# Eight fewer slots in each bucket of a graph kernel's table of edge rows

### What is the reference?

```
h    = silu(concat([x[src], x[dst], edge_attr]) @ eW1 + eb1)      # 50000 edges x 128
m    = silu(h @ eW2 + eb2)
agg  = segment_sum(m, src, 50000)                                 # by source node
u    = silu(concat([x, agg]) @ nW1 + nb1)
out  = layernorm(x + (x + u @ nW2 + nb2))
```

### What does the change do?

The number of slots of a bucket goes from 128 to 120. The block of the table in DRAM shrinks with it, the fill writes 120 rows of 4,224 bytes for each block, the slot load reads 120 of them into 120 partitions, and the comparison and the sum take 120 partitions. The test that sends a kernel to the general path compares with 120. Nothing else is changed.

```diff
-SLOTS = P
+SLOTS = 120
...
         def slot_rows(b, n):
 
-            return table[b * BLOCK_ROWS:(b + n) * BLOCK_ROWS, :].rearrange("(k p b) c -> p k (b c)", p=P, b=BUCKETS_IN_BLOCK)
+            return table[b * BLOCK_ROWS:(b + n) * BLOCK_ROWS, :].rearrange("(k p b) c -> p k (b c)", p=SLOTS, b=BUCKETS_IN_BLOCK)
...
             def load_slots(b):
                 wait(sp, s_u_mm, b - SLOTS_IN + 1)
-                sp.dma_start(slots_in[b % SLOTS_IN].rearrange("p b c -> p (b c)"), slot_rows(b, 1)[:, 0, :]
+                sp.dma_start(slots_in[b % SLOTS_IN][0:SLOTS].rearrange("p b c -> p (b c)"), slot_rows(b, 1)[:, 0, :]
                              ).then_inc(s_slots_in[b % SLOTS_IN], 16)
...
-                    last = nc.tensor.matmul(u_bucket(b, k), slots_in[b % SLOTS_IN][:, k, 0:D],
-                                            owner[b % 3][:, k, :].rearrange("s (r p) -> s r p", r=NODE_ROWS),
+                    last = nc.tensor.matmul(u_bucket(b, k), slots_in[b % SLOTS_IN][0:SLOTS, k, 0:D],
+                                            owner[b % 3][0:SLOTS, k, :].rearrange("s (r p) -> s r p", r=NODE_ROWS),
                                             start=False, stop=True, skip_group_check=True)
...
-                act.dma_start(slot_rows(b, n), empty[:].unsqueeze(1).to_broadcast([P, n, BUCKETS_IN_BLOCK * ROW])
+                act.dma_start(slot_rows(b, n), empty[0:SLOTS, :].unsqueeze(1).to_broadcast([SLOTS, n, BUCKETS_IN_BLOCK * ROW])
                               ).then_inc(s_fill, 16)
...
-                ids = slots_in[b % SLOTS_IN][:, 0:buckets, D:D + 1]
-                V.tensor_tensor(owner[b % 3][:, 0:buckets, :], local_ids[:].unsqueeze(1).to_broadcast([P, buckets, BUCKET]),
-                                ids.to_broadcast([P, buckets, BUCKET]), ALU.is_equal).then_inc(s_owner, 1)
+                ids = slots_in[b % SLOTS_IN][0:SLOTS, 0:buckets, D:D + 1]
+                V.tensor_tensor(owner[b % 3][0:SLOTS, 0:buckets, :],
+                                local_ids[0:SLOTS, :].unsqueeze(1).to_broadcast([SLOTS, buckets, BUCKET]),
+                                ids.to_broadcast([SLOTS, buckets, BUCKET]), ALU.is_equal).then_inc(s_owner, 1)
```

### What does the profiler show before the change?

How to read it: one execution, slowest core, us unless ns; L and a number is a source line. 1 busy time by engine, 2 the same in 40 slices (tenths; PEclk the granted TensorE clock), 3 DMA queues, 4 the chain that set the end, 5 groups by cost and what they waited for, 6 DMA issues and landing times.

```text
span 1548.1 us, 21002 instructions
## 1 busy us (share of the span) xinstructions
PE 1150.9 (74%) x6237; PEld 816.3 (53%) x6237; DVE 783.0 (51%) x2880; ACT 463.3 (30%) x846; POOL 1045.8 (68%) x1268
## 2 busy tenths in 40 slices
PE   3802677788887878886888766668677789999895
PEld 3801344454554544554455444435344479888884
DVE  8941343444444434344354434335333458888885
ACT  0000111122222322222222221212222247777775
POOL 8877466566566565665656666666666648989896
PEclk9999788898999899998999988888888979999998
DMA  9998343555665656655666565556555169999994
GB/s 318 413 412 300 114 138 117 153 182 182 206 189 186 198 182 196 202 179 182 197 204 192 177 180 165 183 154 203 175 168 168 53 243 410 409 409 411 407 406 173
DMA packets 202524, 353.58 MB, mean 228 GB/s; under 512 B 25281, under 2 KB 108801, under 8 KB 202406
## 3 DMA queue, kind: packets, MB, share of 16 engines
q1 hardware_dynamic: 155782, 231.77, 44.2%
q0 software_dynamic: 25024, 52.10, 11.2%
q10 hardware_dynamic: 21600, 68.32, 11.2%
HBM read 225.81 MB, written 126.28 MB: 227 GB/s over the span
## 4 chain that ended last, share of the span: by engine, by line
another core or an unknown queue 32%; PE 29%; issue 14%; DVE 12%; POOL 7%; DMA 3%; ACT 2%; POOLq 0%; ACTq 0%; SPq 0%; DVEq 0%
PE psum L706 5%; PE psum L729 4%; PE psum L780 4%; PE psum L751 4%; PE psum L762 3%; POOL windows L662 3%; DMA ring<-table 3%; PE psum L753 3%; PE psum L795 2%; DVE work L952 2%; PE psum L737 2%; DVE work L1064 1%; POOL table L587 1%; DVE same L1070 1%
## 5 line engine op out<-in xcount | busy, mean ns | idle before, releaser
L587 POOL DMA_INDIRECT table<-qs,pos x391 | 383.2, 980 | 316.1 <-DVE qs L1098 213.6
L539 POOL DMA_INDIRECT ring<-x_d,idx_src x391 | 407.2, 1042 | 128.9 <-issue 118.8
L1055 DVE COPY work<-psum 128x512 f32<-128x512 f32 x98 | 67.7, 691 | 495.1 <-remote 328.3
L706 PE MATMUL psum<-work,windows 128*128 128x256 f32 (+1 forms) x980 | 207.1, 362 | 105.7 <-DVE work L1064 90.6
L706 PEld LDWEIGHTS psum<-work,windows 128*128 128x128 f32 x980 | 180.0, 205 | 189.0 <-issue 170.0
L729 PE MATMUL psum<-xT_in,w_self 128*128 128x320 f32 x314 | 132.6, 508 | 124.0 <-ACT u_out L832 94.8
L780 PE MATMUL psum<-work,ring 128*128 128x80 f32 x1250 | 157.9, 281 | 26.7 <-DVE work L1120 21.9
L780 PEld LDWEIGHTS psum<-work,ring 128*128 128x128 f32 x1250 | 149.6, 196 | 35.9 <-issue 19.5
L838 ACT ACTIVATE work<-psum,b_e 128x512 f32<-128x512 f32 x98 | 67.4, 687 | 286.4 <-remote 171.0
L751 PE MATMUL psum<-work,w_src 128*128 128x512 f32 x196 | 122.4, 709 | 38.5 <-DVE work L1055 38.5
L762 PE MATMUL psum<-work,w_e 128*128 128x512 f32 x196 | 123.0, 715 | 20.1 <-ACT work L838 17.3
(11 more groups left out here) (137 smaller groups left out, 1634.9 us busy)
## 6 DMA issues: line engine op xcount, KB each, us to landing
ring<-table SPq DMA_DIRECT2D x79, 528.0 KB, 10.5
table<-empty ACTq DMA_DIRECT2D x9, 4224.0 KB
edge_rows<-edges_dram SPq DMA_DIRECT2D x98, 384.0 KB
windows<-x_wide_d SPq DMA_DIRECT2D x98, 320.0 KB
xT_in<-xT_d SPq DMA_DIRECT2D x78, 320.0 KB
out<-windows ACTq DMA_DIRECT2D x78, 320.0 KB, 6.2
u_dram<-u_out SPq DMA_DIRECT2D x64, 320.0 KB
own_x<-x_d SPq DMA_DIRECT2D x48, 320.0 KB, 7.9
```

The source lines that it names most:

```text
L539: pool.indirect_dma_start(rows, None, x[:, :], bass.IndirectOffsetOnAxis(ap=idx[:, g * TILES + t:g * TILES + t + 1], axis=0)).then_inc(don ...
L587: pool.indirect_dma_start(table[:, :], bass.IndirectOffsetOnAxis(ap=pos[:, g * TILES + t:g * TILES + t + 1], axis=0), q[g % Q][:, t, :], None,
L706: last = nc.tensor.matmul(p_dst[:, tiles], window[g % WINDOWS][:, j, :], pick[g % 2][:, places], start=j == 1, stop=j == 4, skip_group_che ...
```

### How fast was the old version?

| | |
|---|---|
| time, median of 3 | 1554.37 us |
| time, lowest to highest | 1549.43 to 1554.57 us |
| time of the profiled execution | 1549.58 us |
| span of the profiled execution | 1548.1 us |
| PE busy | 1150.9 us (74%) |
| GpSimd (POOL) busy | 1045.8 us (68%) |
| DVE busy | 783.0 us (51%) |
| ACT busy | 463.3 us (30%) |
| DMA | 353.58 MB, mean 228 GB/s |
| slot loads | 79 of 528.0 KB, median 10.5 us from issue to landing |

### What was expected?

The prediction took DMA to bound the fill and the node part; 0 us for the fill, 0 for the sums and 0 to -6.5 for the loads, likeliest -2, gave 1552 us, range 1541 to 1560.

### Faster or slower?

Run time went up by 6.8%.

The kernel with 120 slots takes 1652.3 us (median of 10 runs) against 1550.61 us (median of 10 of the kernel before): ratio 1.0678, 95% interval 1.0635 to 1.072. It is slower by 102 us, though it moves 348.22 MB in place of 353.58 MB and its engines have the same number of instructions (21,002).

A forecast was written before the change was run, and what follows sets the result against it.

The forecast's parts named there:

- Where the change acts: Fill of the table and node part: DMA is the limit, all 16 engines busy (share 1.03) at 408 to 413 GB/s.
- The faster case that the prediction weighed: Fill and node part: engines share the relief, -6.5 and -6.5 us, 1541 us; faster by over 0.5% had chance 0.25.
- The bytes: Table, 79 blocks: a sixteenth less of 528 KB a block, 2.67 MB less to write and 2.67 MB less to read.
- The step that failed: Fill and slot loads: the busiest DMA engines keep eight rows and end the transfer; only others gain, so little of 6.5 us.
- The count of engines: Transfers of 120 rows: by the Trainium skill, 15 engines with eight rows each; no row of before shows it.
- Fill: 0 us forecast: Fill of the table: 0 us expected from writing 120 rows a block, as the busiest engines stay full.
- Node part: 0 to -6.5 us forecast: Slot loads of the node part: 0 to -6.5 us, likeliest -2; even a real relief partly taken back there.
- The forecast that GpSimd's scaling paces the end from about 1385 us: End of the node part: GpSimd's scaling sets the pace from about 1385 us, with 90 of 100 us busy.
- The way to a slower kernel: Slot loads: an uneven spread delays each by some tenths of a us, about 1563 us; slower by over 0.5% 0.08.
- The compute engines: Sums: TensorE streams the same columns, VectorE and GpSimd the same elements; 0 us.

### Why was the prediction wrong?

The forecast was 1552 us with a range of 1541 to 1560; it came to 1652.3 us, where the kernel before took 1550.61 us. The main cause of the 102 us: transfers between the SBUF and DRAM over 120 partitions run much slower than over 128. By themselves, loads of rows of 4,224 bytes moved 235 GB/s into 120 partitions and 401 GB/s into 128; with only the slot loads put back on 128 partitions, in the changed kernel, the loss shrank from about 100 us to 22 us.

- **Where the change acts.** The prediction had DMA as the limit of the fill and of the node part. In both the DMA engines were full, at 408 to 413 GB/s. In the node part this made the mistake dear: slot loads were on or near the chain of waits, with little slack to hide slower ones. For the fill it was only half right: before, the fill ended at 144.0 us and the first scatter came at 181.2 us, so a shorter fill could not have moved the scatter. The faster case that the prediction weighed, 6.5 us won in the fill, had no way into the time by this wait.
- **The bytes.** Right: 5.36 MB fewer (353.58 to 348.22 MB), the two times 2.67 MB of the forecast. They bought nothing.
- **The step that failed: the busiest engines keep their eight rows, so a transfer ends when it did, and others only gain.** It counted rows for each engine and took the time of a row as given. The mean packet of 4,224 bytes went from 170 to 236 ns in the slot loads and from 171 to 232 ns in the fill. An estimate from these: 15 engines with a row each 232 ns are 273 GB/s, near the 262 GB/s of the fill; 15 engines with rows of the old time would have made 15/16 of 413, 387 GB/s.
- **The count of engines.** The Trainium skill, DMA: Bandwidth & Descriptors, "Why a DMA increments its semaphore by 16 and not by 1", makes it 15 for 120 rows. The trace agrees: a transfer over 120 partitions left 15 packets of 4 bytes where one over 128 left 16, and the DMA share of the fill was 0.94 after 1.03. So the prediction's 15 engines with eight rows each were there. It is the small part. With 112 slots, which divide by 16, the share of the fill was 1.00 and the kernel still took 1632.36 us where the kernel before took 1562.49 us on that chip.
- **What stood in its place.** The partitions of the SBUF are not alike to the DMA engines. The same 64 rows moved at 204 GB/s into partitions 0-63 and at 343 GB/s into 32-95; a packet took 336 and 164 ns in the median, and 164 ns with 128 partitions too. The Trainium skill, SBUF — State Buffer, "Door 1: The DMA port swizzle", has 16 ports, picked by groups of four partitions, with partitions p and p + 32 of each half of the SBUF on one port; by that 0-63 reach eight ports, with a limit near 218 GB/s, and 32-95 all 16. The two measured rates agree. By the same map 0-119, 0-111 and 0-95 reach all 16 ports too, so the number of ports reached does not explain their 235, 259 and 254 GB/s. DMA: Bandwidth & Descriptors of the Trainium skill, "The descriptor swizzle", says that with 128 partitions each engine serves one port of its own. If 120 or 112 are dealt as neighbours, eight or seven to an engine, engines meet at ports; that fits the longer packets of the slot loads, and of the loads of x beside them. This last step is argued and not shown: no run here shows which engine moved which partition. What is shown is that the shape over the partitions makes the packets slower, and for 64 rows that it is their place in the SBUF.
- **Fill: 0 us forecast, 20.3 us measured.** The fill went from 413 to 262 GB/s and ended at 200.9 us in place of 144.0 us, after GpSimd wanted to scatter; its first scatter waited 21.4 us. The first 37 us of the delay fell into slack.
- **Node part: 0 to -6.5 us forecast, +79.7 us measured.** Slot loads landed after 15.3 us in place of 10.5 (medians) and stood in the chain of waits to the end. The forecast that GpSimd's scaling paces the end from about 1385 us held only as long as the loads were fast; with 64.72 of 100 us busy, where it was 90.11, GpSimd now waits.
- **The way to a slower kernel** was named, an uneven spread, with some tenths of a us for each slot load and 1563 us in all. Its direction was right and its size far too small: a load landed 4.8 us later, and the node part took 1.0 us longer for each of its 79 blocks, where the 9 us or so that this case gave are 0.11 us for each load. Its cause, an uneven spread, is the small part above.
- **The compute engines.** No longer work for fewer partitions was right for VectorE (783.0 and 783.6 us busy). TensorE's busy time rose from 1150.9 to 1198.2 us, 41 us of it in the node part, where the mean granted clock fell from 0.95 to 0.84 of 2.4 GHz. That follows the waits: with the slot loads back on 128 partitions the clock of the node part was 0.95 again. How much of the 79.7 us went by way of the lower clock is not separated: in the chain of waits the sums of the slots have 18.6% of 307.2 us before and 19.9% of 386.9 us after, by an estimate 20 us more.

The stride of the table in DRAM is not the cause: with the old stride and 120 rows moved the kernel took 1667.94 us, 105 us above the kernel before on that chip.

### What carries over to other kernels?

Where DMA is the limit, a transfer is priced by rows for each engine and by where in the SBUF they lie, not by its bytes: 128 partitions moved 6% more bytes than 120 and did it at 401 against 235 GB/s. Move the full 128 partitions and use fewer, as the run with the slot loads put back did, before cutting partitions; trimming bytes within each row may serve too, and was not tried here. And ask of each transfer how much slack it has: the fill grew by 57 us and cost 20.3 us, while the slot loads had little. A warning sign is in the windows: a DMA share near 1 with fewer GB/s than another stage reaches; then look at the shapes.

### What did the runs show of the hardware that was not expected?

- Loads of 4,224-byte rows into partitions from 0 on, each shape alone: 128 at 401 GB/s, 120 at 235, 112 at 259, 96 at 254, 64 at 204. A multiple of 16 was not enough.
- 64 partitions from 32 on: 343 GB/s, more than 120, 112 or 96 partitions from 0 on.
- 112 partitions were stored by the fill at 334 GB/s beside other work, and loaded at 259 GB/s alone. The two differ in direction, but also in shape: a transfer of the fill has eight rows for each partition, a load has one. Which of them matters is open.
- A slow shape slows others: packets of 2,560 bytes of the x and other loads in the node part, their shape unchanged, took 141 ns on the mean in place of 104, and 104 ns again with the slot loads put back on 128 partitions.
- Copies of contiguous blocks of 128 and 120 rows from DRAM to DRAM went in 16 pieces each, of 33,792 and 31,680 bytes, where the loads of the same rows into the SBUF went row by row, 4,224 bytes at a time.
